# A fused conditioning, attention and feed-forward kernel: the front's loads, position tests and session weights reordered

## The diff under test

On SyncE's queue the session weights (`wsess`) go ahead of x, and the identity matrix ahead of the first chunk of the query and key weights. On ScalarE's queue the bias table `bs8` takes the place of `wsess`, and `b2row` goes behind `w2c`; both were issued by GpSimd, which now issues `ad` instead, behind `select_rest`. VectorE makes only tile 0's position test in the front's chain, and casts the first chunk of weights behind the first mask instead of ahead of it; the test of tile 1 goes ahead of the first rope, those of tiles 2 and 3 behind `rows`. TensorE chooses the session weights of tiles 2 and 3 (to another bank) inside `condition_first` and not inside the first products; 8 zero matmuls instead of 12 stand at the start, and the four behind `hidden_first` are gone. `hidden(2)` comes ahead of `prefix(2)`. ScalarE clears `vbd` in two halves, one at each side of the first Gelus, and runs the Gelus of tiles 1 and 2 each one step earlier among its casts. GpSimd starts the low parts of the value weights only when all of `qk_low` is done.

```diff
--- before.py
+++ after.py
@@ -32,7 +32,7 @@
 VW = HD + 1
 MAGIC = 12582912.0
 MASKED = -1.0e30
-WARM, WARM_ON, WARM_FIRST = 12, 3, 2
+WARM, WARM_FIRST = 8, 2
 
 
 _layout, _at = {}, 0
@@ -95,7 +95,7 @@
         B_Q, B_K, B_V, B_S, B_MIX, B_Y, B_Z = 0, 1, 2, 3, 5, 6, 7
         B_H, B_A, B_AT = (B_S, B_S, B_S, B_Q), (B_Z, B_Z, B_Z, B_MIX), (B_Y, B_Y, B_Z, B_Z)
         FIRST_H, FIRST_A, FIRST_T = (B_S, B_Q), (B_Z, B_MIX), (B_Y, B_S + 1)
-        B_W, B_BIAS, B_AK, B_AV, B_TURNED = (B_Z, B_V, B_MIX, B_MIX), B_Y, B_MIX, B_V, B_Z
+        B_W, B_BIAS, B_AK, B_AV, B_TURNED = (B_Z, B_V, B_S, B_S), B_Y, B_MIX, B_V, B_Z
 
         def place(name, at, shape, dt=F32):
             return nc.alloc_sbuf_tensor_at("s_" + name, shape, dt, offset=at)
@@ -184,7 +184,7 @@
         paT = sb("paT", [HPC * AD, KC, P])
         assert at <= 224 * KB, at
 
-        names = ("rows_ready places_ready lens_ready inside_placed onehot_ready selected rest_selected w_chosen w_placed warm_ready v_zeroed ones_placed hbias_done hbias_ready "
+        names = ("rows_ready places_ready lens_ready inside_first inside_placed onehot_ready selected rest_selected w_chosen w_placed warm_ready v_zeroed ones_placed hbias_done hbias_ready "
                  "h_first gelu_first a_first a_out_first a_turned_first at_high_first at_low_first "
                  "h_done gelu_done a_done a_out a_turned at_high at_low qk_high_first qk_high qk_low v_high v_split "
                  "wp_high wp_low wf_scaled wf_high wf_low adapter_done prefix_kept prefix_turned keys_ready values_turned values_ready consts_ready scales_ready "
@@ -268,10 +268,10 @@
                 sp.dma_start(wq_raw[:, c, 2 * CH:3 * CH], w_qkv[chunk(c), 2 * CH:3 * CH]).then_inc(wv_in[c], 16)
 
             sp.dma_start(ints[:, :], ints_d).then_inc(ints_in, 16)
+            sp.dma_start(wsess[:, :, :], w_sess.rearrange("(k s) c h -> (s c) k h", k=2)).then_inc(sess_in, 16)
             load_x(0)
-            load_qk(0)
             sp.dma_start(cst[:, FIRST:MID], cst_d[:, FIRST:MID]).then_inc(ident_in, 16)
-            for c in range(1, KC):
+            for c in range(KC):
                 load_qk(c)
             sp.dma_start(cst[:, MID:CST], cst_d[:, MID:CST]).then_inc(cst_in, 16)
             load_x(1)
@@ -334,7 +334,7 @@
             def hidden(t):
 
                 pe.wait_ge(x_in[t], 16)
-                pe.wait_ge(S["w_placed"], 2 if t == 1 else 3)
+                pe.wait_ge(S["w_placed"], 3)
                 if t == 1:
                     pe.wait_ge(S["at_low_first"], 2)
                 if t == 2:
@@ -637,23 +637,18 @@
             pe.transpose(ps[:, B_V, 0:1], b2row[:, :], const("blk4", 1)[:, 0:1])
             done(pe, "selected", 1)
             choose(1).then_inc(S["w_chosen"], 1)
-            for n in range(WARM_ON):
-                pe.matmul(ps[:, B_Y, :], warm[:, 0:P], warm[:, :], start=True, stop=True)
             condition_first(0)
+            done(pe, "rest_selected", 0)
+            choose(2)
             condition_first(1)
-            pe.matmul(ps[:, B_Y, :], warm[:, 0:P], warm[:, :], start=True, stop=True)
+            choose(3).then_inc(S["w_chosen"], 1)
             turn_first(0)
             turn_first(1)
-            queries_keys_first([(0, 0), (1, 0), (0, 2), (1, 2)])
-            pe.wait_ge(S["a_out_first"], 2)
-            done(pe, "rest_selected", 0)
-            choose(2)
-            choose(3).then_inc(S["w_chosen"], 1)
-            queries_keys_first([(2, 0), (2, 2), (3, 0), (3, 2), (0, 1), (1, 1), (2, 1), (3, 1)]).then_inc(S["qk_done"], 1)
+            queries_keys_first([(0, 0), (1, 0), (0, 2), (1, 2), (2, 0), (2, 2), (3, 0), (3, 2), (0, 1), (1, 1), (2, 1), (3, 1)]).then_inc(S["qk_done"], 1)
             hidden(1)
             prefix(1)
+            hidden(2)
             prefix(2)
-            hidden(2)
             condition(1)
             turn(0)
             turn_a(1)
@@ -715,14 +710,18 @@
         @block.scalar
         def _(act):
             act.dma_start(cst[:, 0:FIRST], cst_d[:, 0:FIRST]).then_inc(first_in, 16)
-            act.dma_start(wsess[:, :, :], w_sess.rearrange("(k s) c h -> (s c) k h", k=2)).then_inc(sess_in, 16)
+            act.dma_start(bs8[:, :, :], b_sess).then_inc(bias_in, 16)
             for a in range(2):
                 act.dma_start(w2c[HID * a:HID * (a + 1), :], w2).then_inc(w2_in, 16)
+            act.dma_start(b2row.rearrange("a (b s) -> a b s", b=BPT), b2.rearrange("(a b s) -> a b s", a=1, b=1).to_broadcast([1, BPT, TOK])).then_inc(b2_in, 16)
             act.wait_ge(S["warm_ready"], 1)
             act.activation(spare[:, 0:1], warm[:, 0:1], ACT.Gelu)
             act.wait_ge(first_in, 16)
-            act.activation(vbd.rearrange("p h b d -> p (h b d)"), const("tok").broadcast_to([P, HEADS * BPT * VW]), ACT.Copy, scale=0.0).then_inc(S["v_zeroed"], 1)
-            act.dma_start(ad[:, :, :], ad_t.rearrange("(c p) a -> p c a", p=P)).then_inc(ad_in, 16)
+
+            def clear_values(k):
+                heads = slice(HEADS // 2 * k, HEADS // 2 * (k + 1))
+                act.activation(vbd[:, heads, :, :].rearrange("p h b d -> p (h b d)"), const("tok").broadcast_to([P, HEADS // 2 * BPT * VW]), ACT.Copy,
+                               scale=0.0).then_inc(S["v_zeroed"], 1)
 
             def activate_first(k):
                 act.wait_ge(S["h_first"], k + 1)
@@ -830,19 +829,21 @@
                     so_far(act, "z_done", t, k)
                     act.activation(o[t % 2][:, columns(t, k)], ps[:, Z[k], columns(t, k)], ACT.Copy, bias=MAGIC).then_inc(S["rounded"], 1)
 
+            clear_values(0)
             activate_first(0)
             activate_first(1)
+            clear_values(1)
             at_high_first(0)
             at_high_first(1)
             qk_high(2)
             qk_high(3)
             masks()
             v_high(0)
+            activate(1)
             v_high(1)
-            activate(1)
             v_high(2)
+            activate(2)
             v_high(3)
-            activate(2)
             keep_k(0)
             keep_q(0)
             spread_keys(0)
@@ -941,17 +942,22 @@
                     dve.tensor_copy(b2col[:, :], ps[:, B_V, 0:1])
                 dve.tensor_copy(wsel[:, a:b, :].rearrange("p t h -> p (t h)"), ps[:, B_W[a], HID * a:HID * b]).then_inc(S["w_placed"], 1)
 
+            def inside_first():
+                dve.wait_ge(S["places_ready"], 1)
+                done(dve, "lens_ready", 0)
+                dve.tensor_scalar(inside[0][:, :], inside[TILES - 1][:, :], own_len[:, 0:1], None, ALU.is_lt).then_inc(S["inside_first"], 1)
+
             def inside_of(t):
-                dve.wait_ge(S["places_ready"], 1)
                 if t == TILES - 1:
-                    done(dve, "inside_placed", t - 1)
+                    dve.wait_ge(S["inside_first"], 1)
+                    dve.wait_ge(S["inside_placed"], TILES - 2)
                 dve.tensor_scalar(inside[t][:, :], inside[TILES - 1][:, :], own_len[:, t:t + 1], None, ALU.is_lt).then_inc(S["inside_placed"], 1)
 
             def rows():
                 dve.tensor_scalar(lora_rows[:, :], ints[:, AID], float(P), const("part"), ALU.mult, ALU.add).then_inc(S["rows_ready"], 1)
 
             def place_ones():
-                dve.wait_ge(S["v_zeroed"], 1)
+                dve.wait_ge(S["v_zeroed"], 2)
                 dve.tensor_copy(vbd[:, :, :, HD], const("blk4").unsqueeze(1).broadcast_to([P, HEADS, BPT])).then_inc(S["ones_placed"], 1)
 
             def qk_high_first(c):
@@ -964,7 +970,7 @@
 
             def a_out_first(k):
                 dve.wait_ge(S["a_first"], k + 1)
-                done(dve, "inside_placed", 0)
+                dve.wait_ge(S["inside_first"], 1)
                 done(dve, "w_placed", 1)
                 dve.scalar_tensor_tensor(am[0][:, half_of(k)], ps[:, FIRST_A[k], 0:CH // 2], b2col[:, 0:1], inside[0][:, half_of(k)], ALU.add,
                                          ALU.mult).then_inc(S["a_out_first"], 1)
@@ -980,7 +986,7 @@
                 if t == 3:
                     done(dve, "a_turned", 0)
                 done(dve, "a_done", t - 1)
-                done(dve, "inside_placed", t)
+                done(dve, "inside_placed", t - 1)
                 dve.scalar_tensor_tensor(am[t % 2][:, :], ps[:, B_A[t], :], b2col[:, 0:1], inside[t][:, :], ALU.add, ALU.mult).then_inc(S["a_out"], 1)
 
             def at_low(t):
@@ -1137,11 +1143,10 @@
 
             setup()
             done(dve, "lens_ready", 0)
-            for t in range(TILES):
-                inside_of(t)
-            qk_high_first(0)
+            inside_first()
             place_sessions(1, 1, 2)
             a_out_first(0)
+            qk_high_first(0)
             a_out_first(1)
             qk_high_first(1)
             at_low_first(0)
@@ -1149,6 +1154,7 @@
             for c in range(KC):
                 qk_low(c)
             place_sessions(2, 2, TILES)
+            inside_of(1)
             rope(0)
             a_out(1)
             keep_prefix_keys()
```

(6 more changed lines are left out.)

## What the kernel has to compute

```python
W = W_sess[session_ids]; b = b_sess[session_ids]
h = gelu(einsum('bct,bch->bht', x * cmask, W) + b[:, :, None])     # c: the 32 tokens, t: the 512 positions
a = (einsum('bht,hs->bst', h, W2) + b2[None, :, None]) * tmask     # tmask: position < seq_lens

q, k, v = split(einsum('btc,oc->bto', a, w_attn))                  # rope on q and k
y = softmax(mask(rope(q) @ rope(k) / sqrt(16))) @ v
y = y + gating * softmax(rope(q) @ ak / sqrt(512)) @ av            # ak, av: 10 prefix rows through w_attn
x = x + y @ w_proj.T

u = einsum('bsi,boi->bso', x, w_lora[adapter_ids])
xq = round(u / input_scale) * input_scale
x = x + round((xq @ (w_ffn * w_scale).T + bias) / output_scale)
```

## Where the time went without the edit

| | |
|---|---|
| median of 3 runs | 134.73 us (133.06 to 136.11) |
| profiled execution, its own time | 133.6 us |
| its span, slowest of 8 cores | 131.8 us (cores 128.5 to 131.8 us) |
| TensorE busy (PE) | 123.8 us, 94% of the span |
| VectorE (DVE), ScalarE (ACT), GpSimd (POOL) busy | 86.8, 57.4, 42.3 us |
| the chain that ended last | PE 88%, DVE 4%, ACT 3%, issue 2% |
| moved by DMA | 25.22 MB, mean 191 GB/s |

### One profiled run, no edit

How to read it: one execution, slowest core, us unless ns; L and a number is a source line. 1 busy time by engine, 2 the same in 40 slices (tenths; PEclk the granted TensorE clock), 3 DMA queues, 4 the chain that set the end, 5 groups by cost and what they waited for, 6 DMA issues and landing times.

```text
span 131.8 us, 3119 instructions; the slowest of 8 cores (128.5 to 131.8 us)
## 1 busy us (share of the span) xinstructions
PE 123.8 (94%) x1319; PEld 88.0 (67%) x1320; DVE 86.8 (66%) x157; ACT 57.4 (44%) x96; POOL 42.3 (32%) x40
## 2 busy tenths in 40 slices
PE   6997999999999989999999999999999976899990
PEld 2463875454886886884689878648988413797690
DVE  1369969979817943998999279784473882531461
ACT  1942846797680187115329804101681350302131
POOL 6300035807934770000389600247374200000000
PEclk9999999999999999999999999999999999999999
DMA  2888988674999069500008999603999999910004
GB/s 79 214 241 249 336 272 279 223 279 90 318 249 298 32 179 256 209 0 5 0 10 259 286 276 293 239 0 65 298 293 286 308 377 300 328 65 5 0 0 159
DMA packets 8141, 25.22 MB, mean 191 GB/s; under 512 B 2360, under 2 KB 2880, under 8 KB 6080
## 3 DMA queue, kind: packets, MB, share of 16 engines
q0 software_dynamic: 2368, 16.78, 43.0%
q1 hardware_dynamic: 4656, 8.13, 19.0%
q10 hardware_dynamic: 1104, 0.12, 0.7%
HBM read 23.98 MB, written 1.05 MB: 190 GB/s over the span
## 4 chain that ended last, share of the span: by engine, by line
PE 88%; DVE 4%; ACT 3%; issue 2%; DVEq 0%; ACTq 0%
PE ps L373 25%; PE ps L532 9%; PE ps L569 8%; PE ps L590 4%; PE ps L625 4%; PE ps L555 4%; PE ps L468 3%; PE ps L479 3%; PE ps L500 3%; PE ps L346 2%; PE ps L618 2%; PE ps L512 2%; PE ps L601 2%; PE ps L359 2%; PE ps L450 2%
## 5 line engine op out<-in xcount | busy, mean ns | idle before, releaser
L373 PE MATMUL ps<-s_wq_hi,s_ath 128*128 128x512 f32 x48 | 18.8, 408 | 0.1
L373 PE MATMUL ps<-s_wq_hi,s_atl 128*128 128x512 f32 x48 | 18.0, 392 | 0.0
L373 PE MATMUL ps<-s_wq_lo,s_ath 128*128 128x512 f32 x48 | 17.6, 391 | 0.0
L1244 POOL DMA_INDIRECT s_lora<-in_w_lora,s_lora_rows x12 | 13.1, 1091 | 7.1 <-PE ps L468 4.2
L1224 POOL TENSOR_TENSOR s_pa<-s_pa,s_sma 128x320 f32<-128x320 f32 x4 | 3.0, 747 | 27.6 <-DVE s_sma L1079 27.6
L373 PEld LDWEIGHTS ps<-s_wq_hi,s_ath 128*128 128x128 f32 x48 | 8.9, 188 | 2.7 <-issue 0.8
L1235 POOL TENSOR_TENSOR s_wq_lo<-s_wq_raw,s_wq_hi 128x512 fp32r<-128x512 f32 x4 | 5.7, 1430 | 14.8 <-ACT s_wq_hi L743 14.8
L373 PEld LDWEIGHTS ps<-s_wq_hi,s_atl 128*128 128x128 f32 x48 | 9.0, 188 | 2.0
L769 ACT ACTIVATE s_vbd<-ps 32x512 f32<-32x512 f32 x16 | 9.7, 606 | 1.3 <-PE ps L373 1.2
L373 PEld LDWEIGHTS ps<-s_wq_lo,s_ath 128*128 128x128 f32 x48 | 9.0, 188 | 1.7
L812 ACT ACTIVATE s_work<-ps 128x512 f32<-128x512 f32 (+1 forms) x5 | 2.6, 513 | 15.0 <-PE ps L544 15.0
(11 more groups left out here) (178 smaller groups left out, 279.3 us busy)
## 6 DMA issues: line engine op xcount, KB each, us to landing
s_wq_raw<-in_w_qkv SPq DMA_DIRECT2D x4, 512.0 KB, 9.0
s_x<-in_x SPq DMA_DIRECT2D x4, 256.0 KB, 10.4
s_wq_raw<-in_w_qkv SPq DMA_DIRECT2D x4, 256.0 KB, 10.5
s_wp_raw<-in_w_proj SPq DMA_DIRECT2D x1, 1024.0 KB, 13.4
s_wf_raw<-in_w_ffn SPq DMA_DIRECT2D x1, 1024.0 KB, 11.2
out_rows<-s_o_even SPq DMA_DIRECT2D x2, 256.0 KB, 4.8
s_ws<-in_w_scale SPq DMA_DIRECT2D x1, 256.0 KB, 9.7
s_bi<-in_bias SPq DMA_DIRECT2D x1, 256.0 KB, 9.2
```

Of the source, the lines that this page charges most:

```text
L373: return pe.matmul(ps[:, third, :], (ath, atl)[a][:, t, c, :], wq[b][:, c, third * CH:(third + 1) * CH], start=first, stop=last_one)
L1244: pool.indirect_dma_start(table(n), None, lora_src, bass.IndirectOffsetOnAxis(ap=lora_rows[:, n:n + 1].bitcast(U32), axis=0)).then_inc(arr ...
```

## A guess before measuring

TensorE, busy for 94% of the span, was taken to bound the kernel, so only the front could gain: 1.1 us there, less about 0.4 us for the second hidden tile, net 0.7 us: 134.0 us, 132.2 to 135.6 in 8 of 10.

## On the chip

New time over old: 1.0258, so slower.

The change made the kernel slower: 136.91 us (median, 136.16 to 137.09, four runs) against 134.18 us (133.06 to 136.11, four runs; the table above has the median of three of them). The ratio is 1.0258, 95% interval 1.0183 to 1.0332, so the loss is clear, and whether it is more than 2% is not.

A forecast was written before the change was run, and what follows sets the result against it.

The forecast's parts named there:

- the gain ahead of the products: Front: fewer zero matmuls (1.8 us), position tests (1.20 us) and weight choice (0.84 us) removed start products some 2 us earlier.
- The bound by the last chunk of weights: End of front: last query and key chunk, cast by 15.7, then 2.8 us of products; end about 18.6, 1.1 us gained.
- The cost of the second hidden tile ahead of the prefix values: Behind the front: second hidden tile waits for a 1.27 us Gelu, half the prefix work covering it; gives back about 0.4 us.
- The rival: First products: fewer zero matmuls and a gap before the last chunk double 5.84 us, ending near 139 us; chance 0.05.

## Afterwards

### Why the prediction was wrong

The forecast was 134.0 us, a gain of 0.7 us, with a range up to 135.6; measured were 136.9 us.

**The main cause.** Two edits each make TensorE work at half its pace through much of the front (all up to the end of the first 24 products of queries and keys) on some of the eight cores, and the slowest core is the time. One edit moved the 0.5 KB load of `b2row` to ScalarE's queue: on the slowest core it was issued at 3.12 us and landed at 10.8, TensorE stood idle 2.88 us for it, and the granted clock was then 0.52 for 10.5 us. The other cut the zero matmuls at the start from twelve to eight. The changed kernel has the ratio 1.026 to the kernel before. With the load put back on GpSimd's queue it is 1.020: one core of the traced execution still took 1.98 us instead of 1.09 for its first hidden layer, and ended its front at 23.4 us, the others at 18.4 to 19.3. With the twelve zeros put back as well the ratio is 0.996 (0.990 to 1.002). Each edit alone, made in the kernel before, costs nearly as much as the whole change: eight zeros 1.021, the late load 137.04 us in one run against 132.7 to 134.2. (With eight zeros there, TensorE also idled up to 2.97 us for the session weights, so that ratio is not for the count alone.) So the two do not add up: either of them already slows some core in nearly every run. What decides which core falls is open: in the changed kernel a wait of 1.34 us for `b2row` lowered the pace on one core, and one of 1.75 us did not on another.

**The sum on the slowest core.** The transpose of `b2row` moved from 8.83 to 10.81 us (+2.0). From there to the first product it took 6.3 us instead of 4.2 (+2.1); a core that kept its pace took 3.8 us for the same instructions. The products took 7.5 us instead of 6.6 (+0.9). The front ended 5.0 us later, at 24.65 instead of 19.65. Behind it another 0.7 us was lost up to the first scores (33.27 against 27.59 us). The span grew by only 3.3 us: of the 2.4 us between, 1.8 are a stretch in which the slowest core before had idled ahead of its last adapter products, and the one after did not; why, is open.

**The step that failed** is the gain ahead of the products: with four zero matmuls and the position tests gone, they would "start the products some 2 us earlier, at about 11 us". On the slowest core they started at 17.1 us instead of 13.0. The step looked at the arrival of the session weights alone. It left out that `b2row`, which TensorE's program waits for ahead of the next choice of session weights, would be issued 1.1 us later and behind four other loads on ScalarE's queue. The trace before had the warning: 5.7 to 8.0 us to landing for the two loads of `w2c` on that queue. Issued at 3.1 us with such a time, `b2row` lands at 8.8 to 11.1 us, and the transpose had stood at 8.83. The step also counted the four zeros as 1.8 us saved and their effect on the pace as nothing, where eight zeros alone cost the 1.020 above. With the load and the twelve zeros put back, the products did start at 11.3 to 12.7 us.

**The bound by the last chunk of weights held, at half its gain.** The prediction said that the front can't end before that chunk is cast and twelve products of 2.8 us have followed, and put the end at 18.6 us, a gain of 1.1. With both causes out, the chain of seven of the eight cores runs through exactly that: landing, cast of 1.07 us, twelve products in 2.97 to 3.01 us. The end came at 18.4 to 19.7 us, mean 19.0, against a mean of 19.4 over the cores before. So the term of 1.1 us was really 0.5 us: the products took 3.0 us and not 2.8, 0.14 us passed between cast and products, and the cast began at 14.8 us in the mean and at 15.6 on the slowest core, not at 14.7.

**The cost of the second hidden tile ahead of the prefix values** was priced at 0.4 us. TensorE waited 0.48 us there, and from the first hidden tile to the scores it took 8.62 us instead of 7.95: 0.7 us. With 0.5 gained and 0.7 given back, the rest of the change is worth about nothing by this sum; the runs gave 0.996, with 1 inside the interval. The predicted 0.7 us of gain is neither shown nor excluded.

**The rival was the right one, but was given 5%.** The prediction named it: the products at the slow pace of the opening matmuls, near 139 us. Its cause, fewer zeros and a gap, is what happened, though the gap that mattered was ahead of the transpose of `b2row`, not ahead of the last chunk, and one core had no gap at all. With both causes out, waits of up to 1.5 us for the casts of the weights left the pace at full. Its price of 5.8 us doubled all products (on top of 134.0 us that is 139.8, not 139); in fact only the first eight or nine of 24 ran at the low pace on the slowest core, and the work between the transpose and the products did too. The chance of 5% has no reason beside it. The rows had one against it: on the slowest core before, the twelve zero matmuls ran at the slow pace to their end at 6.5 us, just when the real work began.

### What to carry to other kernels

Before a small load goes to another queue, write down when it is issued, what stands ahead of it on that queue, and when its first reader wants it; 0.5 KB took 7.6 us to land. Zero matmuls at the start aren't filler to be trimmed to the time that they seem to waste: try their removal alone, and look at every core, since one core in eight that stays at the low clock sets the time. Where the metric is the slowest core, compare the cores within one execution first: two of them, with the same program, lay 5.6 us apart, and the rows of both showed where.

### What the runs showed of the hardware

- The pace and the record of the granted clock can part. The opening matmuls took 0.44 us each (5.30 us for twelve) and later ones 0.22 us, at a recorded clock of 1.00 in both stretches. On core 6 of the changed kernel, until about 17 us, and on core 3 with the load of `b2row` put back, until about 19 us, the front ran at half pace with a recorded 1.00. The Trainium skill, page "TensorE: Matmul & The Clock Gate", section "Seeing it yourself", warns that the trace events of the clock gate have been seen to be unreliable; these cores agree with that, and the duration of a known matmul is the safer sign.
- When the pace rises is not the same on every core, even within one execution. Twelve zero matmuls took 5.30 us on the slowest core before, all at the low pace, and 4.38 us on core 6 of the same execution. With both causes put back they took 4.20 to 5.30 us; at 0.44 and 0.22 us each, 4.20 us is about five at the full pace (an estimate).
- Idle stretches of much the same length had either outcome. In the changed kernel 1.34 us lowered the pace on core 1 and 1.75 us did not on core 2; with eight zero matmuls ahead of the wait, the 1.27 us left on core 5 did; with both causes out, 1.51 us on core 5 did not. Twelve waits for `b2row`, of 1.96 to 3.07 us, in the traces of the changed kernel and of the late load with twelve zeros (in the old and in the new order) were all followed by the low pace.
- The position test of tile 1, 128 x 512, took about 0.48 us on seven cores of the kernel with both causes put back, and 1.56 us on its core 7, where a subtraction on GpSimd (1.27 us) began in the same moment, at 18.12 us. In the changed kernel, it took 1.53 to 1.55 us on all eight cores, each time within 0.03 us of such a start. That the two share something is likely, but it was not tested alone.
- Left open: whether `b2row` was late for its place behind `w2c` or for ScalarE's queue itself. In the changed kernel it landed 5.7 to 7.6 us after its issue there, at 3.0 to 3.1 us, and it took 3.2 to 4.0 us as the first load on GpSimd's queue, issued at 1.28. That queue isn't always the quicker one: before, with `b2row` second on it at 2.01 us, it took 5.8 to 6.4 us, and in the changed kernel the 20 KB of `ad`, issued there at 5.0 to 6.5 us, took 7.6 to 8.8. That points to the time of issue, but no run separates the two.
